# Transposing the normalised rows by DMA in the first pass of a graph transformer layer, with the edge targets found in the second pass

### Which function is being tuned?

```python
def _layernorm(x, axis=-1, eps=1e-05):
    m = jnp.mean(x, axis=axis, keepdims=True)
    v = jnp.var(x, axis=axis, keepdims=True)
    return (x - m) / jnp.sqrt(v + eps)

def reference(x, src, dst, ...):        # x (10000, 512) f32, 2500 edges, dst sorted
    def gnn(x, edge_index, W, b):
        loop = jnp.arange(N)
        src = jnp.concatenate([edge_index[0], loop])
        dst = jnp.concatenate([edge_index[1], loop])
        deg = jax.ops.segment_sum(jnp.ones(src.shape), dst, num_segments=N)
        deg_inv_sqrt = jnp.where(deg > 0, jax.lax.rsqrt(deg), 0.0)
        norm = deg_inv_sqrt[src] * deg_inv_sqrt[dst]
        h = x @ W
        return jax.ops.segment_sum(h[src] * norm[:, None], dst, num_segments=N) + b

    def mix(x, W_in, b_in, Wq, Wk, Wv, W_out, b_out):
        x_mid = (x @ W_in + b_in)       # 8 heads of 64
        q = softmax(x_mid @ Wq, axis=-1)    # over the 32 slices
        k = softmax(x_mid @ Wk, axis=-2)    # over the 10000 rows
        v = x_mid @ Wv
        kv = einsum('bhns,bhnc->bhsc', k, v)
        return einsum('bhns,bhsc->bhnc', q, kv) @ W_out + b_out

    xn = _layernorm(x)
    x = x + gnn(xn, ...) + mix(xn, ...)
    return x + ffn(_layernorm(x), ...)  # top 2 of 8 experts, then a layernorm
```

### What was edited?

ScalarE no longer copies a normalised fp32 tile to fp16: it makes both the normalised fp32 tile and the high half from x, with a scale and a shift that GpSimd computes. VectorE's normalisation is gone; it still makes the low half. The eight transposes on TensorE and the copy from PSUM are gone: two DMAs issued by SyncE, one for each half, transpose from SBUF to SBUF. The h product is ordered by halves, all that needs the high half first. The six operations of the edge targets and their row of targets move to the second pass, which already loads that row. The order of the stages on every engine is new.

```diff
+                    nc.gpsimd.tensor_scalar(shift[:, q:q + 1], mv[:, b, 0:1], rs[:, q:q + 1], -1.0, ALU.mult,
+                                            ALU.mult).then_inc(shift_ok, 1)
...
+                def transpose_high(t):
+                    b = t.slot(R)
+                    sp.wait_ge(x_hi_ok, t.n + 1)
+                    stand_alone(sp)
+                    if t.base >= R:
+                        sp.wait_ge(qk_ps, t.n + 1 - R)
+                    stand_alone(sp)
+                    sp.dma_start_transpose(xT[:, b, 0].rearrange("p (k n) -> p k n", k=KD), x16[:, b, 0]
+                                           ).then_inc(xT_hi_in[b], 16)
...
-                over_tiles(sp, X, [(3, load), (1, load_targets), (1, store_halves), (0, store)])
+                over_tiles(sp, X, [(1, transpose_high), (1, transpose_low), (3, load), (2, store_halves), (0, store)])
...
-                over_tiles(pool, X, [(-2, normalise_q), (2, rstd), (0, gather_dinv), (0, keep_dinv)])
+                over_tiles(pool, X, [(-2, normalise_q), (3, rstd), (0, gather_dinv), (0, keep_dinv)])
...
-                over_tiles(dve, X, [(1, norm), (-2, totals), (0, find_earlier), (-1, bias_q), (1, low_half),
-                                    (-2, reciprocals), (-1, bias_k), (0, distance_to_spare), (-1, row_max),
-                                    (2, statistics), (0, distance_if_before), (-1, less_max), (-1, column_max),
-                                    (0, target_or_spare), (2, aggregate), (0, self_loop), (0, keep_target),
-                                    (-3, low_q)])
+                over_tiles(dve, X, [(-1, bias_q), (-1, bias_k), (-1, row_max), (-1, less_max), (2, low_half),
+                                    (-2, totals), (-2, reciprocals), (-1, column_max), (0, self_loop),
+                                    (3, statistics), (3, aggregate), (-3, low_q)])
...
-                def high_half(t):
-                    b = t.slot(R)
-                    act.wait_ge(xn_ok, t.n + 1)
+                def halve(t):
+                    b, q = t.slot(R), t.slot(X)
+                    act.wait_ge(shift_ok, t.n + 1)
                     if t.base >= R:
-                        act.wait_ge(xT_ps, t.n + 1 - R)
+                        act.wait_ge(x_lo_ok, t.n + 1 - R)
+                    nc.scalar.activation(xn[b][:], xb[:, q, :], ACT.Identity, bias=shift[:, q:q + 1],
+                                         scale=rs[:, q:q + 1]).then_inc(xn_ok, 1)
+                    if t.base >= R:
+                        act.wait_ge(xT_hi_in[b], 16 * t.uses(R))
                         act.wait_ge(x16_out[b], 16 * t.uses(R))
-                    nc.scalar.activation(x16[:, b, 0, :], xn[:], ACT.Copy).then_inc(x_hi_ok, 1)
-
-                def transposed(t):
-                    b = t.slot(R)
-                    act.wait_ge(xT_ps, t.n + 1)
-                    if t.base >= R:
-                        act.wait_ge(qk_ps, t.n + 1 - R)
-                    nc.scalar.activation(xT[:, b], ps_x[:, b], ACT.Copy).then_inc(xT_ok, 1)
+                    nc.scalar.activation(x16[:, b, 0, :], xb[:, q, :], ACT.Identity, bias=shift[:, q:q + 1],
+                                         scale=rs[:, q:q + 1]).then_inc(x_hi_ok, 1)
...
-                over_tiles(act, X, [(1, high_half), (-3, high_q), (0, h_rows), (1, transposed), (-1, exponent)])
+                over_tiles(act, X, [(2, halve), (-1, exponent), (0, h_rows), (-3, high_q)])
...
-                parts = ((0, keep.w_hi), (1, keep.w_hi), (0, keep.w_lo))
+                parts = ((0, keep.w_hi), (0, keep.w_lo), (1, keep.w_hi))
...
-                    pe.wait_ge(xT_ok, t.n + 1)
+                    pe.wait_ge(xT_hi_in[b], 16 * (t.uses(R) + 1))
...
-                    for k in range(KD):
-                        for n, (half, ws) in enumerate(parts):
+                    for n, (half, ws) in enumerate(parts):
+                        if half == 1:
+                            pe.wait_ge(xT_lo_in[b], 16 * (t.uses(R) + 1))
+                        for k in range(KD):
...
-                over_tiles(pe, X, [(0, h_product), (-3, q_transposes), (1, transposes), (0, qk_product)])
+                over_tiles(pe, X, [(0, h_product), (-3, q_transposes), (0, qk_product)])
...
-                over_tiles(dve, X, [(3, less_max), (1, low_k), (2, same_target)])
+                over_tiles(dve, X, [(3, less_max), (1, low_k), (2, same_target), (2, find_earlier),
+                                    (1, distance_to_spare), (1, distance_if_before), (0, target_or_spare),
+                                    (0, keep_target)])
```

More of the change, by code:

```diff
@@ L218, in prepare @@
                                       "dinv_out", "spare_out"))
-        (filled, ident_ok, earlier_ok, iota_ok, pool_own, peaks_ok, peak_all_ok, deg_ok, dinv_ok, dve_own,
+        (filled, ident_ok, iota_ok, pool_own, peaks_ok, peak_all_ok, deg_ok, dinv_ok, dve_own,
          winT_ps, winT_ok, wqk_ps, wqk_ok, bcolB_ok, brow_ps, hot_ok, deg_ps, dinvT_ps, dinvT_ok,
@@ L222, in prepare @@
             m.sem("p_" + n) for n in (
-                "filled", "ident_ok", "earlier_ok", "iota_ok", "pool_own", "peaks_ok", "peak_all_ok", "deg_ok",
+                "filled", "ident_ok", "iota_ok", "pool_own", "peaks_ok", "peak_all_ok", "deg_ok",
                 "dinv_ok", "dve_own", "winT_ps", "winT_ok", "wqk_ps", "wqk_ok", "bcolB_ok", "brow_ps", "hot_ok",
@@ L231, in _ @@
                 own.do(nc.gpsimd.memset(keep.ident[:], 0.0))
-                own.do(nc.gpsimd.memset(keep.earlier[:], 1.0))
                 nc.gpsimd.memset(bd[:], 0.0).then_inc(filled, 1)
@@ L242, in _ @@
                                         channel_multiplier=1).then_inc(ident_ok, 1)
-                nc.gpsimd.affine_select(out=keep.earlier[:], in_=keep.earlier[:], compare_op=ALU.is_gt,
-                                        fill=0.0, base=0, pattern=[[-1, P]], channel_multiplier=1
-                                        ).then_inc(earlier_ok, 1)
                 own.do(nc.gpsimd.affine_select(out=f.ident16[:], in_=f.ident16[:], compare_op=ALU.not_equal,
@@ L428, in first_pass @@
         xb = m.sb("a_x", [P, X, D])
-        xn = m.sb("a_xn", [P, D])
+        xn = (m.sb("a_xn", [P, D]), keep.g[:, 1, :])
         x16 = m.sb("a_x16", [P, R, 2, D], F16)
@@ L438, in first_pass @@
         rs = m.sb("a_rs", [P, X])
+        shift = m.sb("a_shift", [P, X])
         top = m.sb("a_top", [P, R, HEADS])
@@ L442, in first_pass @@
         dinv_rows = m.sb("a_dinv_rows", [P, 1])
-        ps_x = m.ps("ap_x", [P, R, 2, D], F16)
         ps_qk = m.ps("ap_qk", [P, R, D])
@@ L451, in first_pass @@
         x16_out = m.sems("a_x16_out", R)
-        (stats_ok, mv_ok, var_ok, rstd_ok, xn_ok, x_hi_ok, x_lo_ok, xT_ps, xT_ok, qk_ps, h_ps, k_ok, kmax_ok,
+        xT_hi_in, xT_lo_in = m.sems("a_xT_hi_in", R), m.sems("a_xT_lo_in", R)
+        (stats_ok, mv_ok, var_ok, rstd_ok, shift_ok, xn_ok, x_hi_ok, x_lo_ok, qk_ps, h_ps, k_ok, kmax_ok,
          q_in_ok, bias_ps, bias_ok, top_ok, less_ok, exp_ok, total_ok, recip_ok, q_ok, q_ps, qT_hi_ok, qT_lo_ok,
@@ L455, in first_pass @@
             m.sem("a_" + n) for n in (
-                "stats_ok", "mv_ok", "var_ok", "rstd_ok", "xn_ok", "x_hi_ok", "x_lo_ok", "xT_ps", "xT_ok",
+                "stats_ok", "mv_ok", "var_ok", "rstd_ok", "shift_ok", "xn_ok", "x_hi_ok", "x_lo_ok",
                 "qk_ps", "h_ps", "k_ok", "kmax_ok", "q_in_ok", "bias_ps", "bias_ok", "top_ok", "less_ok",
@@ L459, in first_pass @@
                 "q_ps", "qT_hi_ok", "qT_lo_ok", "h_ok", "y_ok"))
[L461 to L466, removed]
         index_ok, dinv_kept = m.sem("a_index_ok"), m.sem("a_dinv_kept")
@@ L489, in store, with transpose_low @@
                                  ).then_inc(y_out[t.slot(X)], 16)
+                def transpose_high(t):
[7 more added lines that the diff above has]
+                                           ).then_inc(xT_hi_in[b], 16)
+                def transpose_low(t):
+                    b = t.slot(R)
+                    sp.wait_ge(x_lo_ok, t.n + 1)
+                    stand_alone(sp)
+                    if t.base >= R:
+                        sp.wait_ge(qk_ps, t.n + 1 - R)
+                    stand_alone(sp)
+                    sp.dma_start_transpose(xT[:, b, 1].rearrange("p (k n) -> p k n", k=KD), x16[:, b, 1]
+                                           ).then_inc(xT_lo_in[b], 16)
                 def store_halves(t):
@@ L517, in rstd @@
                     pool.wait_ge(var_ok, t.n + 1)
-                    nc.gpsimd.tensor_tensor(rs[:, t.slot(X):t.slot(X) + 1], var[:, b], keep.mhalf[:], ALU.pow
-                                            ).then_inc(rstd_ok, 1)
+                    q = t.slot(X)
+                    nc.gpsimd.tensor_tensor(rs[:, q:q + 1], var[:, b], keep.mhalf[:], ALU.pow).then_inc(rstd_ok, 1)
+                    pool.wait_ge(rstd_ok, t.n + 1)
+                    if t.base >= X:
+                        pool.wait_ge(x_hi_ok, t.n + 1 - X)
```

(111 more changed lines are left out.)

### What did one profiled run look like?

The page is one execution under the profiler, slowest core; times in us unless marked ns, Lnnn a source line. Parts: engine busy times, 40 slices in busy tenths (PEclk is TensorE's granted clock), DMA queues, the critical chain, the costliest instruction groups (busy, mean ns, idle before and its releaser), DMA issues. The chain is left out here.

```text
span 1135.6 us, 23910 instructions
## 1 busy us (share of the span) xinstructions
PE 1028.7 (91%) x6213; PEld 582.3 (51%) x6213; DVE 876.1 (77%) x2367; ACT 620.7 (55%) x1289; POOL 552.8 (49%) x983
## 2 busy tenths in 40 slices
PE   4199999999999999995999966899999999999983
PEld 3055555555555555552444433466666666666651
DVE  4579889898898988884445427458989988998987
ACT  2255444455454445543455523577777777777762
POOL 4033332333333333332444431368878887887893
PEclk9599999999999999997999988899999999999998
DMA  3245555555555555543988883213333333333112
GB/s 85 57 172 182 178 181 185 177 186 187 184 176 185 179 178 188 187 148 120 233 235 236 229 160 112 84 57 103 105 103 111 105 110 104 111 111 102 67 63 88
DMA packets 105451, 163.69 MB, mean 144 GB/s; under 512 B 23626, under 2 KB 28793, under 8 KB 105393
## 3 DMA queue, kind: packets, MB, share of 16 engines
q1 hardware_dynamic: 94704, 152.49, 41.8%
q0 software_dynamic: 5120, 10.50, 4.4%
q10 hardware_dynamic: 5568, 0.02, 0.3%
HBM read 75.41 MB, written 87.47 MB: 143 GB/s over the span
## 5 line engine op out<-in xcount | busy, mean ns | idle before, releaser
L747 PE MATMUL ap_h<-w_hi,a_xT 128*128 128x512 f16 x632 | 189.3, 381 | 1.1 <-ACT a_xT L712 1.1
L769 PE MATMUL ap_qk<-w_hi,a_xT 128*128 128x512 f16 x632 | 188.0, 379 | 0.0
L722 ACT ACTIVATE qT_hi<-ap_q 128x256 f32 (+1 forms) x79 | 30.3, 383 | 185.7 <-PE ap_q L781 185.7
L524 POOL TENSOR_TENSOR a_q<-a_q,a_total 128x256 f32<-128x256 f32 x79 | 48.4, 613 | 167.0 <-DVE a_total L625 167.0
L747 PE MATMUL ap_h<-w_lo,a_xT 128*128 128x512 f16 x316 | 120.4, 381 | 0.0
L769 PE MATMUL ap_qk<-w_lo,a_xT 128*128 128x512 f16 x316 | 119.8, 379 | 0.0
L1470 PE MATMUL cp_z<-k_logits 128*128 128x264 f16 x948 | 119.5, 276 | 0.0
L1501 PE MATMUL cp_o<-k_logits 128*128 128x512 f16 x474 | 115.2, 379 | 0.0
L1449 PE MATMUL cp_a<-k_logits,qT_hi 128*128 128x512 f16 x316 | 107.9, 385 | 7.2 <-PEq L1119 7.2
L1743 POOL TENSOR_TENSOR k_logits<-k_logits 128x512 f32<-128x512 f32 x79 | 108.4, 1373 | 1.6 <-ACT c_x L1590 1.5
L999 PE MATMUL bp_g<-b_x,b_k_hi 128*128 128x512 f16 (+1 forms) x316 | 95.9, 385 | 11.3 <-DVE b_k_lo L920 11.3
(11 more groups left out here) (264 smaller groups left out, 2509.0 us busy)
## 6 DMA issues: line engine op xcount, KB each, us to landing
a_x<-in_x SPq DMA_DIRECT2D x78, 256.0 KB, 2.8
x_table<-a_x SPq DMA_DIRECT2D x78, 256.0 KB, 3.0
h_table<-a_h SPq DMA_DIRECT2D x78, 256.0 KB, 2.1
y_table<-a_x SPq DMA_DIRECT2D x78, 256.0 KB, 2.0
b_x<-x_table SPq DMA_DIRECT2D x78, 256.0 KB, 3.9
c_y<-y_table SPq DMA_DIRECT2D x78, 256.0 KB, 2.7
out_x<-k_logits SPq DMA_DIRECT2D x78, 256.0 KB, 2.0
k_logits<-in_L_mix_W_in SPq DMA_DIRECT2D x2, 1024.0 KB, 7.0
```

The lines of the kernel that those rows point to most:

```text
L747: last = nc.tensor.matmul(ps_h[:, b, :], xT[:, b, half, k * P:(k + 1) * P], ws[:, k, D:2 * D], start=(k == 0 and n == 0), stop=(k == KD - ...
L769: last = nc.tensor.matmul(ps_qk[:, b, :], xT[:, b, half, k * P:(k + 1) * P], ws[:, k, 0:D], start=(k == 0 and n == 0), stop=(k == KD - 1 a ...
```

### How fast was the old version?

| | before |
|---|---|
| time, median of 3 (lowest, highest) | 1136.36 us (1135.04, 1137.82) |
| the profiled execution's own time | 1137.46 us |
| its span in the profile | 1135.6 us |
| TensorE busy | 1028.7 us, 91% |
| VectorE busy | 876.1 us, 77% |
| ScalarE busy | 620.7 us, 55% |
| GpSimd busy | 552.8 us, 49% |
| mean granted TensorE clock | 0.966 |
| DMA moved | 163.69 MB, mean 144 GB/s |

### Did it help?

New time over old: 1.0655, so slower.

The kernel after takes 1211.51 us, median of 4 runs (1210.64 to 1213.85), against 1137.09 us before in the same comparison: ratio 1.0655, 95% interval 1.0625 to 1.0685. It is 74 us slower, where 1105 us was forecast.

What follows compares the result with a forecast made beforehand. The prediction took TensorE to bound the first pass, busy for all of 100.00 us. From 1136.4 us it took 35.5 for the transposes and added 2 for edge operations and 2 for the fill: 1105 us, range 1096 to 1172.

Steps and rivals of the forecast that it cites:

- If nothing else comes to bind, a tile falls to 5.40 us: First pass: without its eight transposes TensorE's tile falls from 5.85 to 5.40 us, saving 35.5 us over 79 tiles.
- The 0.45 us: First pass, TensorE: time of the eight fp16 transposes taken out, within a tile of 5.85 us.
- stays under TensorE: First pass: VectorE, busy 89.78 of 100.00 us, loses normalisation and edge operations and so does not bind.
- had half its time free: First pass: ScalarE, busy 50.03 of 100.00 us before the change, has room for its new work.
- ScalarE trades a wide PSUM copy for a second normalising pass: First pass: ScalarE's work is exchanged, one copy for one pass, on an engine with half its time free.
- would add 0.8 us and stay hidden: First pass: two 128 KB transposing DMAs at the plain transfers' rate fit the 2.2 us left of a tile.
- The way to the other side: First pass: transposing DMAs or their issue take 3.1 us a pair, tile 6.3 us, kernel 1176 us; slower 0.32.
- The edge operations were put at 2 us: Second pass: some 20 edge groups of six short VectorE operations put 2 us on the path.
- The fill of the first pass, put at 2 us: Start of the first pass: filling it through a DMA adds about 2 us.

### Why was the prediction wrong?

The kernel after took 1211.5 us against 1137.1 before, and the forecast was 1105, with a range to 1172. The main cause: in the first pass a loop of waits over three engines sets the time of a tile, 6.71 us where it was 5.84. VectorE aggregates the statistics of a tile; GpSimd makes scale and shift; ScalarE makes the fp32 rows and the high half (the halving); VectorE makes the low half, and in its own list this stands ahead of the next tile's statistics and aggregation. Once round, from one aggregation to the next, took 6.91 us in the tile that was read. The halving is in the very next turn of the lists behind the aggregation that it needs, and VectorE stood idle 1.28 us in each tile for the high half. With the halving, the low half and their store put one tile later, and the load of x between the two transposing DMAs, the kernel took 1145.9 us at 5.89 us a tile: 65.6 of the 74.4 us came back. With the load moved alone it took 1210.0 us.

Point by point:

- **"If nothing else comes to bind, a tile falls to 5.40 us": the step that failed.** The prediction weighed only amounts of work and the DMAs against that tile; the way from VectorE over GpSimd and ScalarE back to VectorE, which the new order of stages makes, had no term. It took the tile to 6.71 us. The 0.45 us themselves were right for TensorE alone. With the low half just ahead of VectorE's self loop (the sum of x and the scaled h, which ends a tile), the h product began at 300.10 us and the last matmul of the tile at 305.30, with no wait between; one more matmul's spacing of 0.22 us gives 5.42. But something else did bind.
- **VectorE "stays under TensorE", ScalarE "had half its time free": true and beside the point.** I added up busy time. After the change VectorE was busy for 78.15 of 100 us and ScalarE for 39.87, where it had been 89.78 and 50.03, and the pass got slower. (The shares fell because the tile grew: VectorE has 0.7815 x 6.71 = 5.24 us of a tile, as before with 0.8978 x 5.84. The normalisation and the edge operations left its list, but the self loop takes 0.35 us longer; the rest of that was not looked into.) What counted was the time round the loop. Before, GpSimd's short part alone (0.19 + 0.55 us) stood between the aggregation and VectorE's own normalisation, and VectorE filled it with the self loop and the low half of q. The change put a third GpSimd operation (0.27 us) and two ScalarE passes (0.81 and 0.80 us) into the gap, 3.53 us from the start of the aggregation to the start of the low half.
- **"ScalarE trades a wide PSUM copy for a second normalising pass": true by amount.** But ScalarE works its list in order, and what stands behind the halving inherits its wait, the copy of h above all. With the low half moved behind the self loop, VectorE waited 1.4 us a tile for that copy and the kernel took 1230.7 us.
- **The two transposing DMAs "would add 0.8 us and stay hidden": hidden is right for the kernel as it is.** Replacing both by plain DMAs of the same bytes gave 1207.8 us, 3.7 us less. Their engine time I put too low: the DMA share was 0.64 at 6.71 us a tile with them, 0.56 at 6.68 with plain copies and 0.55 at 5.84 before, so that the pair takes about 1.1 us, an estimate from these shares. They are not free on SyncE either, 1.2 us of issue each, and they come out of hiding when VectorE makes the low half late: with it behind the self loop the kernel took 1230.7 us with them and 1193.5 with plain DMAs.
- **The way to the other side was named wrongly.** I gave it to the DMA queue or SyncE's issue, with 6.3 us a tile and 1176 us. The direction would have been met, and 40 of the 74 us, but by a mechanism that the run with plain DMAs, 1207.8 us, excludes; and the range ended at 1172. That TensorE is seen waiting for a transposing DMA says only who came last: SyncE issued it late because it had waited for VectorE.
- **The edge operations were put at 2 us of the second pass: they cost nothing that shows.** Its products ran from first to last in 136.5 us, against 142.9 before, though VectorE does the six operations, 1.2 us, more for each group of edges. Six more kernels with this second pass had 139.0 to 142.4 us, so that a shorter second pass can't be counted on.
- **The fill of the first pass, put at 2 us, took 5.6 us** in this trace, and 2.7 in that of the kernel with only the load moved, whose transposing DMAs are the same. The third pass is 6.5 us longer in the profiled execution, 417.6 us for 411.1, with the same 2512 matmuls. In its last 118 us the granted clock of TensorE was 0.93, where it had been 0.97 in the last 112 before. In the traces of the six other kernels with the change the third pass is 414.1 to 414.2 us, so about 3 us go with this one execution and 3 us with the change. Why stays open.

The lines of the kernel before on which the second point rests, VectorE and then GpSimd (start us, us, what):

```profile
303.61 0.17 DVE L573 BATCH_NORM_AGGREGATE a_mv<-a_stats 128x2 f32<-128x6 f32 x1
304.56 0.75 DVE L681 SCALAR_TENSOR_TENSOR a_x<-a_h,dinv,a_x 128x512 f32<-128x512 f32 x1 [0.77 <-ACT a_h L731]
305.23 0.42 DVE L629 SCALAR_TENSOR_TENSOR qT_lo<-ap_q,qT_hi 128x256 f32 x1
305.56 0.54 DVE L560 TENSOR_SCALAR a_xn<-a_x,a_mv,a_rs 128x512 f32<-128x512 f32 x1
...
303.94 0.19 POOL L515 TENSOR_SCALAR a_var<-a_mv 128x1 f32<-128x1 f32 x1 [1.49 <-DVE a_mv L573]
304.22 0.55 POOL L518 TENSOR_TENSOR a_rs<-a_var,mhalf 128x1 f32<-128x1 f32 x1
```

What is left of the idea, 1145.9 us and still 0.9% over the kernel before, is 5.89 us a tile, 0.49 over TensorE's 5.40. The trace of that run shows SyncE waiting 49.2 / 68 = 0.7 us a tile for the store of y to land before it may load x, VectorE 0.4 us for x, and TensorE for transposed halves. VectorE is itself nearly full there, 357.95 of 400 us, with a self loop that is still 0.35 us longer than before the change. That these are the rest was read and not tested.

### What carries over to other kernels?

When work moves to another engine, busy shares say only what can't be beaten; write down, for each handover, how many turns of the list lie between the producer and the consumer, and add up the loop from a stage back to itself through the other engines' lists. If that sum is over the target for a tile, the stage needs one more tile of distance, not less work. When a DMA is what an engine waits for, look at what its queue waited for before blaming the DMA.

### What did the runs show of the hardware?

A DMA that transposes 128x512 fp16 from SBUF to SBUF held SyncE for 1.20 us, and landed 2.4 us after its issue; a plain one of the same 128 KB held it for 0.47 to 0.49 us and landed in 2.0. A pair adds an estimated 1.1 us of all DMA engines (share times tile, 0.64 x 6.71 after and 0.55 x 5.84 before), and its 262 KB in that time make about 240 GB/s. The Trainium skill, in "DMA: Bandwidth & Descriptors", section "Latency and other measured facts", gives 261 GB/s for transposes with a non-contiguous middle dimension and 350 to 400 for contiguous ones; the trace's estimate is near the first of the two.

The self loop on VectorE, the same instruction with two SBUF inputs, took 752 ns in the median before and 1104 ns after. After, it started at 302.50 us, inside GpSimd's scaling of q:

```profile
302.37 0.69 POOL L536 TENSOR_TENSOR a_q<-a_q,a_total 128x256 f32<-128x256 f32 x1 [2.86 <-DVE a_total L630]
```

With the low half ahead of the self loop, the two no longer met in most tiles, and it took 752 ns again in the median of that run. So 0.35 us a tile of the kernel after is this meeting, and it lies in the loop; what it is worth by itself was not run. With the halves one tile later the two still meet, at a median of 1105 ns, and there it also happens the other way round, in 18 of 79 tiles: the self loop began 0.19 us ahead of GpSimd's instruction and took 1.37 us or a little more, longer by all of GpSimd's 0.62.

```profile
305.21 1.37 DVE L640 SCALAR_TENSOR_TENSOR a_x<-a_h,dinv,a_x 128x512 f32<-128x512 f32 x1
...
305.40 0.62 POOL L536 TENSOR_TENSOR a_q<-a_q,a_total 128x256 f32<-128x256 f32 x1
```

The Trainium skill says in "SBUF — State Buffer", section "Who interferes with whom", that a VectorE instruction with two SBUF inputs contends with a GpSimd one that reads SBUF; the traces agree. It also says there that the order of issue decides which of the two is held up; the traces don't show that, since VectorE's was the longer one whichever began first, by 0.35 us where GpSimd began first and by 0.62 where VectorE did.
